# Mamba stage: decay and prefix rows spread over the partitions by DMA through DRAM instead of one-hot matmuls; identity of the scan in PSUM

## The diff under test

The decays `ex` and prefixes `ul` of a row are stored to DRAM once each. For each tile two transfers read them back with the source row repeated over the partitions: the decays of both heads to all 128 partitions (512 KB), the prefixes of each head to 64 partitions (256 KB in all). Both targets have two buffers, and the transfers are issued on SyncE's queue inside the same order of pieces. The one-hot matmuls, the splits into high and low parts on VectorE, and ScalarE's copy of the prefix out of PSUM are gone. The identity that the scan adds moves from SBUF to PSUM bank 3, so the scan still has one operand from each memory: decays from SBUF, identity from PSUM.

```diff
--- before.py
+++ after.py
@@ -700,11 +701,8 @@
         wo, gw = sb("wo", [P, MI, D]), sb("gw", [P, MI])
         cw, cb, skip = sb("cw", [P, NCONV, TAPS]), sb("cb", [P, NCONV]), sb("skip", [P, MI])
         dtb, am = sb("dtb", [P, 1]), sb("am", [P, 1])
-        eyes = sb("eyes", [P, TQ, P])
-        eye = eyes[:, 0, :]
+        eye = sb("eye", [P, P])[:]
         ones = sb("ones", [P, 1])
-        sel = sb("sel", [P, HM], F32R)
-        selp = sb("selp", [P, MI, P], F32R)
         d1 = sb("d1", [P, S])
         ps = ctx.enter_context(nc.psum_tensor("mb_ps", [P, 8, 512], F32))
         s = Signals(nc, "mb")
...
@@ -761,9 +757,8 @@
                 for j in range(2):
                     e.dma_start(skip[j * 64:(j + 1) * 64, :], a["skip"].rearrange("(m j) -> j m", j=2)[j:j + 1, :].broadcast_to([64, MI]),
                                 allow_slow_non_contiguous=True).then_inc(small_loaded.sem, 16)
-                w.wait_ge(sel_loaded)
-                e.activation(sel[:], sel_f[:], ACT.Copy)
-                e.activation(selp[:].rearrange("p m (j d) -> p (m j) d", j=2), sel_f[:].unsqueeze(2).broadcast_to([P, HM, 64]), ACT.Copy)
+                w.wait_ge(eye_loaded)
+                e.activation(ps[:, EYES, :].rearrange("p (c t) -> p c t", c=TQ), eye.unsqueeze(1).broadcast_to([P, TQ, P]), ACT.Copy)
                 w.wait_ge(am_loaded)
                 for n, at in enumerate((0, 32)):
                     e.activation(am[at:at + HM, :], am[at:at + HM, :], ACT.Exp).then_inc(am_exp.sem, 1)
...
@@ -791,11 +784,11 @@
         lm, gm = sb("lm", [P, 2, S]), sb("gm", [P, 2, 2, S])
         xp = sb("xp", [P, 2, TQ, P])
         xw = sb("xw", [P, 2, TQ - 1, P])
-        pb, hs, yw = sb("pb", [P, S]), sb("hs", [P, TQ - 1, P]), sb("yw", [P, S])
+        de, pb = sb("de", [P, 2, 2, S]), sb("pb", [P, 2, S])
+        hs, yw = sb("hs", [P, TQ - 1, P]), sb("yw", [P, S])
         u, sq, ssq = sb("u", [P, MI, S]), sb("sq", [P, S]), sb("ssq", [P, S])
         bt, ct, bk, g = sb("bt", [P, S]), sb("ct", [P, S]), sb("bk", [P, TQ, P]), sb("g", [P, S])
         v, ex, ul = sb("v", [P, S]), sb("ex", [P, S]), sb("ul", [P, S])
-        dec2, pre2 = sb("dec2", [P, S], F32R), sb("pre2", [P, S], F32R)
         dtT, dg, dl = sb("dtT", [P, TQ, HM]), sb("dg", [HM, TQ, HM]), sb("dl", [P, TQ, HM])
         o, so = sb("o", [P, 2, D]), sb("so", [P, TQ])
         starts, ends = slice(0, S, P), slice(P - 1, S, P)
...
@@ -896,12 +890,6 @@
 
                 def scan(b):
                     def weights(m):
-                        for j in range(2):
-                            h = 2 * m + j
-                            w.wait_ge(decay_low, b)
-                            w.wait_ge(pb_ready, b, m - 2 if m >= 2 else -1)
-                            w.wait_ge(l_ready, b, h - 2)
-                            e.matmul(ps[:, 3 + j, :], sel[:, h:h + 1].broadcast_to([P, P]), dec2[:], start=True, stop=True).then_inc(de_spread.sem, 1)
                         yield
                         w.wait_ge(x_ready, b, m)
                         w.wait_ge(xp_ready, b, m - 1)
@@ -930,10 +918,6 @@
                                 last = e.matmul(ps[rows_j, 5, c * P:(c + 1) * P], xp[:, m % 2, c, rows_j], gm[:, m % 2, j, c * P:(c + 1) * P], start=True, stop=True)
                         last.then_inc(yi_summed.sem, 1)
                         yield
-                        w.wait_ge(prefix_low, b)
-                        w.wait_ge(l_ready, b, min(2 * m + 2, HM - 2))
-                        w.wait_ge(pb_ready, b, m - 1)
-                        e.matmul(ps[:, 3, :], selp[:, m, :], pre2[:], start=True, stop=True).then_inc(pb_spread.sem, 1)
                         w.wait_ge(cb_ready, b, 0)
                         w.wait_ge(h_step, b, 3 * m + 2)
                         w.wait_ge(t_ready, b, m - 1)
@@ -1042,9 +1026,6 @@
                             n = m - 1
                             yield
                             yield
-                            w.wait_ge(pb_spread, b, n)
-                            w.wait_ge(t_ready, b, n - 1)
-                            e.activation(pb[:], ps[:, 3, :], ACT.Copy).then_inc(pb_ready.sem, 1)
                             w.wait_ge(u_ready, b, n)
                             if n > 1:
                                 w.wait_ge(ssq_added, b, n - 2)
@@ -1122,17 +1103,10 @@
                     w.wait_ge(starts_kept, b)
                     e.memset(ex[:, starts], 0.0).then_inc(starts_cleared.sem, 1)
                     w.wait_ge(starts_cleared, b)
-                    w.wait_ge(l_ready, b - 1)
-                    e.tensor_copy(dec2[:], ex[:]).then_inc(decay_high.sem, 1)
-                    w.wait_ge(decay_high, b)
-                    e.tensor_tensor(dec2[32:64, :], ex[32:64, :], dec2[32:64, :].bitcast(F32), ALU.subtract).then_inc(decay_low.sem, 1)
+                    w.wait_ge(prefix_stored, b - 1)
                     e.tensor_tensor_scan(ul[:], ex[:], d1[:], 0.0, ALU.mult, ALU.add).then_inc(prefix.sem, 1)
+                    yield
                     w.wait_ge(prefix, b)
-                    w.wait_ge(pb_spread, b - 1)
-                    e.tensor_copy(pre2[:], ul[:]).then_inc(prefix_high.sem, 1)
-                    w.wait_ge(prefix_high, b)
-                    e.tensor_tensor(pre2[32:64, :], ul[32:64, :], pre2[32:64, :].bitcast(F32), ALU.subtract).then_inc(prefix_low.sem, 1)
-                    yield
                     e.tensor_tensor(dg[:], eye[0:HM, 0:HM].unsqueeze(1).broadcast_to([HM, TQ, HM]),
                                     ul[0:HM, ends].unsqueeze(2).broadcast_to([HM, TQ, HM]), ALU.mult).then_inc(ends_spread.sem, 1)
                     w.wait_ge(small_turned, b)
@@ -1154,10 +1128,10 @@
                     def weights(m):
                         for j in range(2):
                             h = 2 * m + j
-                            w.wait_ge(de_spread, b, h)
+                            w.wait_ge(decay_loaded[m % 2], b * MI // 2 + m // 2)
                             w.wait_ge(gm_ready, b, h - 2)
                             w.wait_ge(xw_ready, b, 2 * m - 1)
-                            e.tensor_tensor_scan(lm[:, j, :], ps[:, 3 + j, :], eyes[:].rearrange("p c t -> p (c t)"), 0.0, ALU.mult, ALU.add).then_inc(l_ready.sem, 1)
+                            e.tensor_tensor_scan(lm[:, j, :], de[:, m % 2, j, :], ps[:, EYES, :], 0.0, ALU.mult, ALU.add).then_inc(l_ready.sem, 1)
                         yield
                         w.wait_ge(x_turned, b, m)
                         w.wait_ge(dtT_ready, b)
@@ -1190,8 +1164,8 @@
                         e.scalar_tensor_tensor(out=yw[:, 0:P], in0=xs[:, f, 0:P], scalar=skip[:, m:m + 1],
                                                in1=ps[:, 5, 0:P], op0=ALU.mult, op1=ALU.add).then_inc(w_first.sem, 1)
                         w.wait_ge(yo_summed, b, m)
-                        w.wait_ge(pb_ready, b, m)
-                        e.tensor_tensor(yw[:, late], ps[:, 6, late], pb[:, late], ALU.mult).then_inc(t_ready.sem, 1)
+                        w.wait_ge(prefix_loaded[m % 2], b * MI // 2 + m // 2)
+                        e.tensor_tensor(yw[:, late], ps[:, 6, late], pb[:, m % 2, late], ALU.mult).then_inc(t_ready.sem, 1)
                         w.wait_ge(t_ready, b, m)
                         e.tensor_tensor(yw[:, late], yw[:, late], ps[:, 5, late], ALU.add).then_inc(ty_ready.sem, 1)
                         w.wait_ge(ty_ready, b, m)
@@ -1279,8 +1253,48 @@
                     load(b, 2)
                     yield
                     load(b, 3)
-                    for n in range(13):
-                        yield
+                    for n in range(10):
+                        yield
+                    w.wait_ge(starts_cleared, b)
+                    e.dma_start(scratch["decay"][b], ex[0:HM, :]).then_inc(decay_stored.sem, 16)
+                    w.wait_ge(prefix, b)
+                    e.dma_start(scratch["prefix"][b], ul[0:HM, :]).then_inc(prefix_stored.sem, 16)
+                    yield
+                    spread_decay(b, 0)
+                    spread_prefix(b, 0)
+                    yield
+                    spread_decay(b, 1)
+                    spread_prefix(b, 1)
+                    yield
+
+                def spread_decay(b, m):
+                    i = b * MI + m
+                    w.wait_ge(decay_stored, b)
+                    if i >= 2:
+                        w.wait_ge(l_ready, 0, 2 * (i - 2) + 1)
+                    e.dma_start(de[:, m % 2, :, :], scratch["decay"][b, 2 * m:2 * m + 2, :].unsqueeze(0).broadcast_to([P, 2, S])).then_inc(decay_loaded[m % 2].sem, 16)
+
+                def spread_prefix(b, m):
+                    i = b * MI + m
+                    w.wait_ge(prefix_stored, b)
+                    if i >= 2:
+                        w.wait_ge(t_ready, 0, i - 2)
+                    for j in range(2):
```

(43 more changed lines are left out.)

## The program it belongs to

```python
def step(h, inp):                       # per token: h is (heads, headdim, state)
    dec, u, bt, ct = inp
    h = h * dec[:, :, None, None] + u[..., None] * bt[:, None, None, :]
    y = jnp.einsum('bhpn,bn->bhp', h, ct)
    return (h, y)

def _mamba2_block(x, norm_w, in_proj_w, conv_w, conv_b, dt_bias, A_log, D_skip, gnorm_w, out_proj_w):
    zxbcdt = _rms(x, norm_w) @ in_proj_w
    z = zxbcdt[..., :D_INNER]
    xBC = zxbcdt[..., D_INNER:D_INNER + CONV_DIM]
    dt = jax.nn.softplus(zxbcdt[..., -H_M:] + dt_bias)
    ...
    xBC = jax.nn.silu(conv)                 # causal convolution of 4 taps over xBC
    xh, Bm, Cm = ...                        # 16 heads of 64; state of 128
    decay = jnp.exp(dt * -jnp.exp(A_log))   # (rows, tokens, heads)
    dbx = dt[..., None] * xh
    _, ys = jax.lax.scan(step, h0, (decay, dbx, Bm, Cm))   # over the 512 tokens
    y = ys + D_skip[None, None, :, None] * xh
    u = _rms(y.reshape(b, L, D_INNER) * jax.nn.silu(z), gnorm_w)
    return resid + u @ out_proj_w

x = cross_attention_0(x, ctx)               # 16 heads, masked, layer norm behind it
h = _mamba2_block(x, ...)
out = cross_attention_1(h, ctx)             # 8 heads
```

## Baseline

| what | before |
|---|---|
| median of 3 runs | 3787.03 us (3784.43 to 3788.87) |
| profiled execution | 3772.34 us, its span 3770.5 us |
| TensorE (PE) busy, whole span | 3387.3 us, 90% |
| VectorE (DVE) busy | 2664.0 us, 71% |
| GpSimd (POOL) busy | 1328.9 us, 35% |
| ScalarE (ACT) busy | 1368.8 us, 36% |
| decay and prefix matmuls | L904 and L936 |
| load of `mb_y`, 256 KB, issue to landing | 3.4 us |

### Its profile

The page is one execution under the profiler, slowest core; times in us unless marked ns, Lnnn a source line. Parts: engine busy times, 40 slices in busy tenths (PEclk is TensorE's granted clock), DMA queues, the critical chain, the costliest instruction groups (busy, mean ns, idle before and its releaser), DMA issues. The chain is left out here.

```text
span 3770.5 us, 47191 instructions
## 1 busy us (share of the span) xinstructions
PE 3387.3 (90%) x17224; PEld 2429.4 (64%) x17224; DVE 2664.0 (71%) x4808; ACT 1368.8 (36%) x2403; POOL 1328.9 (35%) x1168
## 2 busy tenths in 40 slices
PE   8798988898279999999999999999999968998998
PEld 7655555555166676667766776677667736776776
DVE  2289999999566776677666766676668638878884
ACT  2244444454222323232223222332223215545544
POOL 0055555555333443235333532353335311111111
PEclk9899999999689999999999999999999979999999
DMA  4412222221200000000000000000000022222221
GB/s 137 143 59 81 71 77 71 81 81 65 98 18 23 12 18 18 23 12 17 18 23 15 15 18 23 15 15 18 23 15 15 12 97 84 77 103 80 77 77 45
DMA packets 133928, 185.40 MB, mean 49 GB/s; under 512 B 73137, under 2 KB 73777, under 8 KB 127041
## 3 DMA queue, kind: packets, MB, share of 16 engines
q1 hardware_dynamic: 128144, 181.57, 14.5%
q10 hardware_dynamic: 5552, 0.82, 0.1%
HBM read 119.33 MB, written 63.01 MB: 48 GB/s over the span
## 5 line engine op out<-in xcount | busy, mean ns | idle before, releaser
L91 PE MATMUL mb_ps<-mb_yh,mb_wih 128*128 128x512 f32 x1216 | 508.5, 418 | 5.2 <-ACT mb_g L1011 3.8
L93 PE MATMUL mb_ps<-mb_yh,mb_wil 128*128 128x512 f32 x1216 | 482.1, 396 | 0.0
L92 PE MATMUL mb_ps<-mb_yl,mb_wih 128*128 128x512 f32 x1216 | 481.1, 396 | 0.0
L1076 DVE SCALAR_TENSOR_TENSOR mb_cv<-mb_ps,mb_cw,mb_cv 128x511 f32<-128x511 f32 (+2 forms) x480 | 358.9, 748 | 163.1 <-ACT mb_cv L1026 106.7
L959 PE MATMUL mb_ps<-mb_wo,mb_u 128*128 128x512 f32 x1024 | 452.9, 596 | 3.2 <-POOL mb_u L1248 3.2
L1160 DVE TENSOR_TENSOR_SCAN mb_lm<-mb_ps,mb_eyes 128x512 f32<-128x512 f32 x256 | 300.3, 1209 | 208.5 <-PE mb_ps L904 204.4
L1236 POOL TENSOR_TENSOR mb_xw<-mb_xp,mb_lm 128x192 f32<-128x192 f32 x256 | 131.9, 515 | 835.5 <-DVE mb_xp L1165 835.5
L959 PEld LDWEIGHTS mb_ps<-mb_wo,mb_u 128*128 128x128 f32 x1024 | 193.8, 191 | 224.1 <-issue 216.5
L1240 POOL TENSOR_TENSOR mb_gm<-mb_lm,mb_g 128x512 f32<-128x512 f32 x256 | 330.0, 1289 | 0.0
L91 PE MATMUL l_ps<-l_woh,l_ch 128*128 128x512 f32 x512 | 225.6, 441 | 68.2 <-DVE l_cl L1682 33.9
L1248 POOL TENSOR_TENSOR mb_u<-mb_yw,mb_sz 128x512 f32<-128x512 f32 x128 | 167.3, 1307 | 310.0 <-DVE mb_yw L1198 310.0
(11 more groups left out here) (233 smaller groups left out, 7321.7 us busy)
## 6 DMA issues: line engine op xcount, KB each, us to landing
l_x_in<-in_xT SPq DMA_DIRECT2D x16, 1024.0 KB, 6.5
l_xb<-in_x SPq DMA_DIRECT2D x16, 1024.0 KB, 5.5
scratch_y<-l_y SPq DMA_DIRECT2D x16, 1024.0 KB, 3.9
mb_y<-scratch_y SPq DMA_DIRECT2D x64, 256.0 KB, 3.4
scratch_o<-mb_o SPq DMA_DIRECT2D x64, 256.0 KB, 2.3
l_o_in<-scratch_o SPq DMA_DIRECT2D x16, 1024.0 KB, 5.2
l_y_in<-scratch_y SPq DMA_DIRECT2D x16, 1024.0 KB, 7.3
out<-l_ot SPq DMA_DIRECT2D x64, 256.0 KB, 2.0
```

Source lines behind the costliest of these rows:

```text
L91: e.matmul(out, w[0], x[0], start=start, stop=False)
L92: e.matmul(out, w[0], x[1], start=False, stop=False)
L93: return e.matmul(out, w[1], x[0], start=False, stop=stop)
L1076: e.scalar_tensor_tensor(out=cv[:, ring, n:S], in0=ps[:, bank, 0:S - n], scalar=cw[:, j, k:k + 1], in1=cv[:, ring, n:S], op0=ALU.mult, op1 ...
```

## Measured

Faster: a run takes 2.5% less time than it did.

The kernel after takes 3696.57 us (median; 3690.91 to 3701.76) against 3787.95 us: 91.4 us less, a ratio of 0.9753 with a 95% interval of 0.9727 to 0.9779. The forecast was 3682 us, between 3650 and 3720.

A forecast was written before the change was run, and what follows sets the result against it. TensorE's in-order stream was taken to set the pace, VectorE close behind. 6.5 plus 1.8 us per row made 132 us in 16 rows; less a fifth, about 105 us gained: 3682 us, between 3650 and 3720.

The forecast's parts named there:

- Price of the removed matmuls, 0.81 us per tile: TensorE's stream, Mamba stage: two decay matmuls (0.47 us) and one prefix matmul (0.34 us) leave each tile, 6.5 us per row.
- The wait for ScalarE's copy, 1.8 us per row: TensorE's wait for ScalarE's copy of the prefix, 10.1 us in 5.75 rows, goes too.
- The sum: Mamba rows: removed matmuls plus the ended TensorE wait give 8.3 us per row, 132 us in 16 rows.
- The fifth taken off for TensorE's waits for VectorE: Dense stretch shrinks to about 63 us, VectorE wants 58 to 61; some gain becomes waits, leaving about 105 us.
- Scans that start early: VectorE, a row's first tile: scans that waited 13.6 us each row for their matmul start once the transfer lands.
- The rival, late transfers: Transfers queue up, each tile's scans start 1.5 us late; 128 tiles cost 192 us, giving 3847 us; slower 0.06.
- The scan's operand in PSUM: VectorE's scan still reads one operand from PSUM, so its time is left at 1.2 us.

## Looking back

### Why the prediction was right in direction and range, and 15 us too low

**The main cause.** The kernel became 91.4 us faster (0.9753, 0.9727 to 0.9779) because TensorE's in-order stream, which sets the pace of the Mamba stage, lost three matmuls per tile, and because a wait of 2.0 us per row for ScalarE's copy of the prefix went with them. With three equal matmuls per tile put back as ballast the kernel took 3751.23 us: 54.7 of the 91.4 us are the matmuls' time in the stream. The other 36 us stay gained with the ballast in; a row takes 1.7 us less there than before (122.84 against 124.56 us, means of 14 rows), 27 us in 16 rows, and what is gained lies in the turn where the wait for the copy had been (from tile 6 to tile 7 of a row: 11.56 us before, 9.32 us with ballast), less what the row's end takes back. The rest of the 36 us isn't seen in the rows of these two profiled executions; that of before was 15 us below its median. How much of them belongs to that wait, how much to VectorE's spared splits and earlier first scans, and how much to the place where the lower clock falls (below) was not taken apart by a run.

**Price of the removed matmuls, 0.81 us per tile: too high in the stream, and partly inside waits.** The prediction read 0.81 us per tile from starts in the timeline and took it for all eight tiles of a row, 6.5 us; this is the term that was mis-sized. Ballast of the same matmuls costs 3.4 us per row (119.46 to 122.84 us). In the three dense turns from tile 3 to tile 6, where projection matmuls fill TensorE from one tile to the next, it costs 0.68 us each, and the change itself took such a turn from 9.33 to 8.61 us; at 0.68 us eight tiles make 5.4 us. The other 2 us lie inside waits: up to tile 2 of a row the ballast costs 1.0 us, behind tile 7 0.5 us, between tiles 2 and 3 and between tiles 6 and 7 nothing. There TensorE goes round a loop with VectorE: the outputs of one tile, then VectorE's products, the scans of the next tile and the states, then TensorE's matmuls with these states. At the row's end this step took 6.82 us without the ballast (in it a wait of 2.12 us for the states and one of 0.65 us for ScalarE) and 6.76 us with it (one wait of 2.02 us). So taking the matmuls out there only made the waits longer: all of TensorE's waits are 49.6 us in 14 rows with the ballast and 76.8 us without, 1.9 us per row.

**The wait for ScalarE's copy, 1.8 us per row: gone, as forecast.** It had been 28.2 us in 14 rows, 2.0 us per row. With the ballast in and the copy gone TensorE's waits were 49.6 us in 14 rows, against 76.2 us before, so nearly all of it stayed away. That the waits of the kernel after add up to 76.8 us again comes from the removed matmuls and not from the copy.

**The sum.** Counted were 8.3 us per row, 132 us; a row became 5.1 us shorter (124.56 to 119.46 us). Of the 3.1 us that the matmuls fell short, 1.9 us turned into waits and about 1 us is the price itself. The prediction took a fifth off the 132 us and forecast 105 us; against the 91.4 us measured it would have had to take off 31%.

**The fifth taken off for TensorE's waits for VectorE: right in size, wrong in place.** The prediction said that VectorE wants nearly all of the shrunken dense stretch, so that some of the gain, 27 us, turns into waits of TensorE. By the ballast 1.9 us per row did, some 31 us in 16 rows. The fifth was not worked out from rows, so its nearness is in part luck, and the place was another: the dense turns from tile 3 to tile 6 pay the ballast in full, and the waits lie between tiles 2 and 3 and from tile 6 to the row's end. Nor did less work on VectorE bring the missing part out, but the pair that tried it isn't clean. With the scaling of the input rows and the skip term of tokens 128 to 511 left out the kernel after took 3639.09 us, but the kernel before fell further, to 3706.46 us, and the change was then worth 67 us. The granted clock was at 0.50 for 3.4 us in every row of the first and in hardly any of the second, which can cost up to 27 us (an estimate from half the clock), and 24 us are missing to the 91 us; so how much VectorE's load hid stays open. What the timelines show is the length of the loop: even in that kernel after VectorE waited 1.32 us for TensorE before TensorE waited 2.27 us for VectorE. No run isolates it.

**Scans that start early: true and worth little.** The scans of a row's first tile no longer wait for a matmul (81.8 us in a stretch of 700 us), but the next instruction of VectorE's order waits 86.6 us for the transposes of that tile.

**The rival, late transfers: didn't happen.** The decays of a tile land in 4.7 us and are used some 8.6 us after their issue; no scan shows a wait for a transfer, with 100 MB more moved.

**The scan's operand in PSUM: the assumption on which the forecast hung.** The prediction left the scan at 1.2 us because one operand still comes from PSUM. With decays and identity both in SBUF a scan took 1.66 us on average and GpSimd's output product 1.94 instead of 1.30 us, and the kernel took 3800.94 us, 1.0043 of the kernel before (1.0028 to 1.0058). Moving the decays to SBUF without moving the identity to PSUM would have lost more than the matmuls gave.

**TensorE's clock at the row's end.** After its wait of 2.12 us the granted clock falls from 1.00 to 0.50, the lower of its two levels (1.2 instead of 2.4 GHz), and sixteen small matmuls take 1.98 instead of 1.09 us. Kernel after, stretches before and behind the wait (PE, PEld, DVE, ACT, POOL busy, clock, DMA share, GB/s):

```profile
1856.00:1862.00 6.00, 3.26 (x35) 2.86 (x35) 5.86 (x13) 2.66 (x5) 3.33 (x5) 1.00 0.45 131
1864.00:1870.00 6.00, 5.28 (x31) 3.93 (x29) 5.28 (x12) 1.71 (x3) 3.33 (x3) 0.50 0.01 3
```

The kernel with ballast shows the same 1.98 us at the same place, so the clock doesn't explain the difference between these two. Before the change the place varied from row to row, and rows took 123.8 to 125.0 us. In the row that ended at 1800.04 us (125.0 us) the same sixteen matmuls of the last tile ran at 0.50 (first line); in the next row (123.8 us) the clock had been at 0.50 from 1900.7 to 1904.0 us, and they ran at 1.00 (second line):

```profile
1781.15 1.97 PE L930 MATMUL mb_ps<-mb_gm,mb_xp 128*64 128x128 f32 x16
...
1906.55 1.09 PE L930 MATMUL mb_ps<-mb_gm,mb_xp 128*64 128x128 f32 x16
```

So of the 1.7 us per row that stay gained with the ballast, 0.8 us is the distance of the mean row before (124.56 us) from its shortest (123.80 us). That the clock accounts for it is read from these rows; what it costs on its own was not measured.

### What to carry to other kernels

Price a removed instruction turn by turn: it is worth its time in the stream only where its engine doesn't wait later in the same turn; where two in-order engines go round a loop, put equal work back as ballast to see what the path really carries. When an operand moves from PSUM to SBUF, look at whether the instruction now reads two tensors from SBUF while GpSimd reads too, and if so try the other operand in PSUM, which was worth 104 us here. Transfers through DRAM copied rows onto all partitions here without a wait that the rows show: the queues were nearly idle (DMA share 0.03 before), and two buffers gave each transfer a turn of 8.6 us for its 4.7 us.

### What the runs showed of the hardware

A scan with both operands in SBUF and a GpSimd product that reads SBUF held each other up by a whole instruction: the pair of scans went from 2.33 to 3.38 us, the product from 1.30 to 2.14 us, and one such scan took up to 2.26 us. 512 KB of repeated 2 KB rows land in 4.7 us, and the 256 KB loads of input rows went from 3.4 to 4.3 us; neither shows as a wait of an engine in this kernel. At the row's end sixteen small matmuls took 1.98 us at a granted clock of 0.50 and 1.09 us at 1.00, and rows of the same program took 123.8 to 125.0 us according to where the lower clock fell.
